# Sums of three neighbours in the even steps of a spectral-gradient kernel, with ScalarE's high parts a step later

## The chip, the cores and the metric

The kernel runs on one NeuronCore of a Trainium2 chip. The metric is the device time of one execution in microseconds (us), and the time of a kernel is the median over its runs. TensorE (PE) multiplies, with weight loads (PEld) beside it; VectorE (DVE) and ScalarE (ACT) do the elementwise work; GpSimd (POOL) makes edge columns and starts some transfers; SyncE (SP) starts the large ones.

## The reference, cut to what matters

The input x has shape 8 x 512 x 512 x 32 (image, row, column, channel), in float32. Two layers:

```
x = x + irfft2(modes 32x32 of rfft2(gn(x)), mixed over channels by W)
x = x + sqrt(grad_x^2 + grad_y^2 + 1e-6),  the gradients taken of avgpool3(gn(x))
```

gn is a group normalisation over two channels and the whole image. The gradients are 3 x 3 Sobel filters (1 0 -1 / 2 0 -2 / 1 0 -1, over 4, and its transpose) over the 3 x 3 mean of the normalised x. Along a row of the image, then, mean and filter together weigh five neighbouring columns: 1 3 4 3 1 for the smoothing direction and 1 1 0 -1 -1 for the difference. Along the column they are a banded matrix, hmat, by which TensorE multiplies.

## The kernel before, in words

`forward_pass` reads x once, takes its statistics and 32 x 32 modes; `modes_pass` mixes the modes; `gradient_pass` does all the rest and takes most of the time. The change touches `gradient_pass` alone.

**Turns, blocks, steps.** There are 16 turns (8 images, left and right half of the columns). A turn has 4 blocks of 128 rows, a block 16 steps, and a step takes 2 channels (GROUP) over 256 columns and some beside them: 1024 steps. Turn 16 (`s.strip`) does the last 16 rows of all images at once, in 2 blocks of 16 steps without the y matmuls. Turn 0 and the last ones are written out; turns 1 to 14 are one loop over n. On VectorE the 64 steps of a turn are written out within it, and the other engines loop over 4 steps (UNROLL).

**A step s, engine by engine.** TensorE makes y of the step from the columns' modes g_t (`y`, L926 and L927, into yps). VectorE adds it to the input (`add_y`, L1072, into x1, a ring of 8) and adds neighbouring columns (`pairs`, L1084, into pr, 518 elements a partition). A float32 matmul is done here on two parts of 32-bit reduced form: ScalarE writes the high part phi (`high_pairs`, L1030), VectorE the rest plo = pr - phi (`low_pairs`, L1080). TensorE applies the filter (`grad`, L958): with pairs as input the first direction has 2 taps and the second 4, each on plo and on phi, 12 matmuls of 512 columns into gps. ScalarE squares both (`squares`, L1024), VectorE adds them (`add_squares`, L1093, into ssum), ScalarE takes the root (`magnitude`, L1016, into mag), and VectorE writes the result over the input (`result`, L1100, into xb), from which SP stores it.

**The order.** It is written out by hand. Every engine walks through the steps, and in step t does the parts of earlier steps, by the lags:

```
LAG_LO, LAG_GRAD, LAG_SQ, LAG_SUM, LAG_MAG, LAG_OUT = 1, 2, 3, 3, 4, 4
```

So VectorE in step t does add_y(t), plo(t-1), pr(t), ssum(t-3), result(t-4); ScalarE does mag(t-4), sq(t-3), phi(t); TensorE does y(t), grad(t-2). pr, phi, plo, sq, ssum, mag and gps have two buffers each, by the step's parity (`s.two`); yps has one. Semaphores named x_done count the steps of each part.

**g for the next turn, and the strip.** Within a turn the engines also make g_t for the next one, one channel in every second step (`spread`, L912 and L913, into the bank mps): ScalarE writes the high part (`high`, L999), VectorE on partitions 64 to 127 the low part (`low`, L1062). In the other steps TensorE makes 16 rows of y for the strip (also into mps), ScalarE copies them (`put_aside`, L1006) and POOL stores them. Ahead of turn 0 all 32 channels of g are made, over four banks. Turn 15 has no `spread`.

**Edges.** At a block's start VectorE waits for POOL's edge columns (`ghosts_of`, L853 to L858), and these for the load of xb. SP loads block k + 2 when block k has been stored (`turn`); in turn 15 it loads the strips instead, and g_t from strip_y.

Of the kernel before, what the change touches and what calls it, by code (L numbers as in the profile page):

```python
# [30 lines left out]
F32 = mybir.dt.float32  # L31
# [20 lines left out]
PAIRS = WB - 1  # L52
ROW0 = [0, 124, 248, 372]
# [570 lines left out]
def gradient_pass(nc, sb, ps, sem, x, out, od, strip_y, ew_hi, ew_lo, eh_hi, eh_lo, hmat, mean1, gscale,  # L624
# [17 lines left out]

    LAG_LO, LAG_GRAD, LAG_SQ, LAG_SUM, LAG_MAG, LAG_OUT = 1, 2, 3, 3, 4, 4
# [4 lines left out]
    with ExitStack() as gr:  # L648
# [4 lines left out]
        pr = sb("pr", [P, 2, PAIRS * GROUP], at=gr)  # L653
        phi = sb("phi", [P, 2, PAIRS * GROUP], F32R, at=gr)
# [7 lines left out]
        mps = ps("mps", [P, 512], gr)  # L662
# [5 lines left out]
        y_done, x1_done, pairs_done = sem("y_done"), sem("x1_done"), sem("pairs_done")  # L668
# [34 lines left out]
        class Step:  # L703


            def __init__(self, n, k, g0, j, lag=0):
# [10 lines left out]
                self.two = (j - lag) % 2  # L717
                self.variant = 2 if self.strip else VARIANT[k]
# [22 lines left out]
        def g_row(part, n, group, ch):  # L741

            return g_t[part, n, bass.ds(group, 1), :, ch].rearrange("p g w -> p (g w)")
# [6 lines left out]
        banks = [mps[:, 0:WB], yps[:, 0, 0:WB], yps[:, 1, 0:WB], gps[0][:, 0, 0:WB]]  # L750

        with nc.Block() as block:
# [152 lines left out]
            def _(pe):  # L905
# [23 lines left out]
                def put_aside(n, i, slot):  # L929
# [3 lines left out]
                    pe.wait_ge(g_lo, (n + 1) * C + (SLOTS * i + slot if spreads(n) else 0))  # L933
                    alone(pe, passed)
                    cols = slice(BLOCKS * P, BLOCKS * P + STRIP)
                    inverse_h(mps[0:STRIP, 0:WB], g_half(n % 2, i, slot), cols).then_inc(strip_done, 1)
# [10 lines left out]
                def grad(s):  # L947
# [16 lines left out]
                for c in range(C):  # L964

                    need(pe, g_lo, c - UNROLL + 1)
                    make_g(0, banks[c % UNROLL], first_modes[:, c].rearrange("r t v -> r (t v)"))

                def turn(n):
                    def emit(k, g0, j):  # L970
                        s = Step(n, k, g0, j)
                        if not s.strip:
                            if k == 0:


                                first = isinstance(n, int) and n == 0
                                pe.wait_ge(g_lo, C if first else n * C + GROUP * (g0 + j + 1))
                            y(s)
# [13 lines left out]
            def _(act):  # L992
                A = nc.scalar

                def high(m, group, ch, src):

                    act.wait_ge(g_ps, m * C + group * GROUP + ch + 1)
                    alone(act, passed)
                    A.activation(g_row(slice(0, P), m % 2, group, ch), src, ACT.Copy).then_inc(g_hi, 1)  # L999

                def put_aside(n, i, slot):
# [4 lines left out]
                    A.activation(aside[:, slot], mps[0:STRIP, 0:WB], ACT.Copy).then_inc(strip_copied, 1)  # L1006
# [25 lines left out]
                with act.Fori(0, C // UNROLL) as i:  # L1032
                    for j in range(UNROLL):
                        high(0, i * (UNROLL // GROUP) + j // GROUP, j % GROUP, banks[j])
# [14 lines left out]
                for k, g0, j in last_steps:  # L1049
                    magnitude(Step(TURNS, k, g0, j, LAG_MAG))  # L1050
                    if j < LAG_SQ:
                        squares(Step(TURNS, k, g0, j, LAG_SQ))

            @block.vector
            def _(dve):
                V = nc.vector

                def low(m, group, ch, src):

                    dve.wait_ge(g_hi, m * C + group * GROUP + ch + 1)  # L1060
                    dst = g_row(slice(RI, P), m % 2, group, ch)
                    V.tensor_tensor(dst, src[RI:P], dst.bitcast(F32), ALU.subtract).then_inc(g_lo, 1)  # L1062
# [11 lines left out]
                def low_pairs(s):  # L1074
# [5 lines left out]
                    V.tensor_tensor(plo[:, s.two], pr[:, s.two], phi[:, s.two].bitcast(F32), ALU.subtract).then_inc(lo_done, 1)  # L1080
# [24 lines left out]
                with dve.Fori(0, C // UNROLL) as i:  # L1105
                    for j in range(UNROLL):
                        low(0, i * (UNROLL // GROUP) + j // GROUP, j % GROUP, banks[j])

                def turn(n):
                    def emit(k, g0, j):  # L1110
# [39 lines left out]
```

## Time and profile before

| | before |
|---|---|
| median of 3 runs | 4824.63 us (4823.76 to 4825.41) |
| profiled execution, its time | 4824.51 us |
| its span | 4822.8 us |
| PE busy | 4431.0 us, 92% |
| DVE busy | 4381.1 us, 91% |
| ACT busy | 2936.5 us, 61% |
| POOL busy | 829.2 us, 17% |
| mean granted TensorE clock | 0.969 of full |

The profile is of one execution. Span counts from the first to the last instruction. Busy is the time in which an engine has at least one record open; records of neighbouring instructions overlap, so the time that one more instruction takes is read from start to start. "Idle before, releaser" is the time in which an engine had no record open, and what ended it; "issue" means that the profile shows nothing that it waited for. Clock is the TensorE clock as granted, where 1.00 is 2.4 GHz.

### The profile page before, as it was taken

Reading aid. Unit: us, or ns where it says so; the run is one execution under the profiler, and the core shown is the slowest. Engines: PE = TensorE matmul, PEld = TensorE weight load, DVE = VectorE, ACT = ScalarE, POOL = GpSimd, SP = SyncE. Lnnn points to the kernel's source line nnn. Section 1 sums busy time; section 2 is a strip of 40 time slices with the busy share of each in tenths; the row PEclk is TensorE's granted clock in tenths of the full one; section 3 lists DMA queues with packets and bytes.
Section 4 is the critical chain, followed back from the end, with each engine's and each line's share of the span. In section 5 each row is a group of like instructions: output and inputs, shape, how many; then the busy total and the mean of one; then the engine's idle time right before and its main releaser. Section 6 shows DMA issues by size and latency. Waiting matters only on the chain.

```text
span 4822.8 us, 92360 instructions
## 1 busy us (share of the span) xinstructions
PE 4431.0 (92%) x23882; PEld 3396.0 (70%) x23882; DVE 4381.1 (91%) x8076; ACT 2936.5 (61%) x4554; POOL 829.2 (17%) x1427
## 2 busy tenths in 40 slices
PE   5888886369999999999999999999999999999984
PEld 2333333258888888888888888888888888888863
DVE  6999997569999999999999999999999999999984
ACT  1221213447777777777777777777777777777763
POOL 2000000012222222222222222222222222222100
PEclk9999997579999999999999999999999999999997
DMA  9999993044554444445454444454544444455465
GB/s 323 364 371 355 367 367 128 0 165 159 167 171 164 158 150 150 150 154 171 163 173 157 150 150 150 155 170 161 176 156 149 150 150 155 164 169 173 181 145 91
DMA packets 143873, 882.87 MB, mean 183 GB/s; under 512 B 25633, under 2 KB 34274, under 8 KB 109570
## 3 DMA queue, kind: packets, MB, share of 16 engines
q1 hardware_dynamic: 110306, 836.42, 49.7%
q0 software_dynamic: 33344, 44.37, 3.7%
q14 instruction: 192, 1.57, 0.1%
q8 instruction: 31, 0.51, 0.0%
HBM read 595.35 MB, written 285.35 MB: 183 GB/s over the span
## 4 chain that ended last, share of the span: by engine, by line
PE 73%; DMA 3%; issue 1%; DVE 1%; ACT 0%; SPq 0%; DVEq 0%; POOL 0%; ACTq 0%; POOLq 0%
PE gps L958 58%; PE yps L926 5%; PE yps L927 5%; DMA xb<-x_dram 2%; PE mps L912 1%; PE mps L913 1%; PE mps L927 1%; PE mps L926 1%; DMA out_dram<-xb 1%; DMA stage<-mixed_modes 1%; DVE x L1072 0%; DMA g_t<-mixed_modes 0%; DVE ssum L1093 0%; DVE xb L1100 0%; ACT g_t L999 0%
## 5 line engine op out<-in xcount | busy, mean ns | idle before, releaser
L958 PE MATMUL gps<-plo,hmat 128*128 128x512 f32 x6336 | 2514.0, 397 | 47.6 <-DVE plo L1080 42.7
L958 PE MATMUL gps<-phi,hmat 128*128 128x512 f32 x6336 | 2502.8, 395 | 0.0
L958 PEld LDWEIGHTS gps<-plo,hmat 128*128 128x128 f32 x6336 | 1196.9, 189 | 300.3 <-DVE plo L1080 50.3
L958 PEld LDWEIGHTS gps<-phi,hmat 128*128 128x128 f32 x6336 | 1196.8, 189 | 235.2
L1030 ACT ACTIVATE phi<-pr 128x518 fp32r<-128x518 f32 x1056 | 674.8, 639 | 1019.2 <-PE gps L958 630.8
L1024 ACT ACTIVATE sq<-gps 128x1024 f32<-128x1024 f32 x1056 | 1062.7, 1006 | 0.0
L1016 ACT ACTIVATE mag<-ssum,eps_t,gscale 128x512 f32<-128x512 f32 x1024 | 824.6, 805 | 57.5 <-issue 51.4
L1072 DVE TENSOR_TENSOR x<-xb,yps 128x520 f32<-128x520 f32 x1024 | 708.2, 692 | 63.3 <-issue 35.7
L1100 DVE SCALAR_TENSOR_TENSOR xb<-x,mean,mag 128x512 f32<-128x512 f32 x1024 | 763.2, 745 | 0.0
L1093 DVE TENSOR_TENSOR ssum<-sq 128x512 f32<-128x512 f32 x1056 | 722.2, 684 | 9.7 <-ACT sq L1024 9.5
L1080 DVE TENSOR_TENSOR plo<-pr,phi 128x518 fp32r<-128x518 f32 x1056 | 729.6, 691 | 0.9 <-ACT phi L1030 0.9
L1084 DVE TENSOR_TENSOR pr<-x 128x518 f32<-128x518 f32 x1056 | 730.3, 692 | 0.0
L313 DVE BATCH_NORM_STATS2 bn<-xa 128x6 f32<-128x256 f32 x2048 | 671.3, 411 | 46.8 <-DMA xa<-x_dram 44.0
L863 POOL DMA_DIRECT2D stage<-mixed_modes x482 | 360.0, 747 | 2011.6 <-POOLq L389 936.3
L250 PE MATMUL zps<-xa,fh_t 128*64 128x512 f32 x2048 | 476.3, 606 | 109.1 <-DMA xa<-x_dram 109.0
L873 POOL DMA_DIRECT2D strip_y<-aside x512 | 273.0, 533 | 1679.4 <-ACT aside L1006 1640.7
L926 PE MATMUL yps<-g_t,eh_lo 128*128 (+1 forms) x2048 | 538.4, 284 | 22.8 <-DVE x L1072 20.7
L927 PE MATMUL yps<-g_t,eh_hi 128*128 (+1 forms) x2048 | 536.1, 283 | 0.0
L250 PEld LDWEIGHTS zps<-xa,fh_t 128*64 128x64 f32 x2048 | 175.3, 138 | 396.0 <-issue 392.1
L926 PEld LDWEIGHTS yps<-g_t,eh_lo 128*128 128x128 f32 x2048 | 385.4, 188 | 41.9 <-issue 28.5
L289 ACT ACTIVATE zs<-zps 128x512 f32<-128x512 f32 x128 | 76.5, 598 | 544.1 <-PE zps L250 544.1
L927 PEld LDWEIGHTS yps<-g_t,eh_hi 128*128 128x128 f32 x2048 | 385.7, 188 | 1.4
(115 smaller groups left out, 2500.2 us busy)
## 6 DMA issues: line engine op xcount, KB each, us to landing
xa<-x_dram SPq DMA_DIRECT2D x128, 2048.0 KB, 11.0
out_dram<-xb SPq DMA_DIRECT2D x128, 1792.0 KB
xb<-x_dram SPq DMA_DIRECT2D x64, 2080.0 KB, 10.7
xb<-x_dram SPq DMA_DIRECT2D x64, 2048.0 KB, 14.0
stage<-mixed_modes POOLq DMA_DIRECT2D x482, 64.0 KB, 2.9
out_dram<-xb SPq DMA_DIRECT2D x96, 192.0 KB
strip_y<-aside POOLq DMA_DIRECT2D x512, 16.2 KB, 2.9
g_t<-strip_y SPq DMA_DIRECT2D x2, 4160.0 KB, 30.6
```

What stands on the lines that cost most here:

```text
L313: last = nc.vector.bn_stats(bn[:, g, i], v[:, :, :, GROUP * g:GROUP * (g + 1)])
L926: T.matmul(dst, eh_lo[:, cols], rhs, start=True, stop=False)
L927: return T.matmul(dst, eh_hi[:, cols], rhs, start=False, stop=True)
L958: last = T.matmul(gps[s.two][:, d], hmat[:, s.variant, m], part[:, s.two, w * GROUP:(w + HALF) * GROUP], start=(i == 0), stop=(i == len(to ...
L1016: A.activation(mag[:, s.two], ssum[:, s.two], ACT.Sqrt, bias=eps_t[:], scale=scale).then_inc(mag_done, 1)
L1024: A.activation(sq[:, s.two], gps[s.two][:], ACT.Square).then_inc(sq_done, 1)
L1030: A.activation(phi[:, s.two], pr[:, s.two], ACT.Copy).then_inc(hi_done, 1)
L1072: V.tensor_tensor(dst, src, y, ALU.add).then_inc(x1_done, 1)
L1080: V.tensor_tensor(plo[:, s.two], pr[:, s.two], phi[:, s.two].bitcast(F32), ALU.subtract).then_inc(lo_done, 1)
L1084: V.tensor_tensor(pr[:, s.two], x1[:, s.ring, 0:PAIRS * GROUP], x1[:, s.ring, GROUP:WB * GROUP], ALU.add).then_inc(pairs_done, 1)
L1093: V.tensor_tensor(ssum[:, s.two], sq[:, s.two, 0], sq[:, s.two, 1], ALU.add).then_inc(sum_done, 1)
L1100: V.scalar_tensor_tensor(dst, x1[:, s.ring, 2 * GROUP:(2 + HALF) * GROUP].rearrange("p (w c) -> p w c", c=GROUP), s.of_group(mean1, strip_ ...
```

## The change

**Threes.** In even steps (KIND "r") the filter's input is the sum of three neighbouring columns instead of two: then the first direction has 2 taps and the second 3, so 10 matmuls instead of 12. Odd steps (KIND "p") stay as they were. The sum of three is made on VectorE in two operations. `pairs` now writes, into a new tile `even`, the sums x[1]+x[2], x[3]+x[4] and so on: 129 sums of 2 channels, 258 elements. `threes` adds to each such sum the outer neighbour on its left, and again the one on its right, which gives two adjacent sums of three: 516 elements, into pr. It comes behind `add_squares`.

**ScalarE's order.** phi(t-1), sq(t-3), mag(t-4) in step t, where it was mag(t-4), sq(t-3), phi(t).

**g for two channels.** mps has two banks, one per channel. `high` and `low` wait for both channels and do them in one instruction, every fourth step. Ahead of turn 0 the banks are mps and yps, two channels each.

```diff
+THREES = WB - 2
+EVENS = THREES // 2
+KIND = "rp"
+TAPS = {"p": ([(0, 0), (1, 3)], [(2, 0), (3, 1), (3, 2), (2, 3)]),
+        "r": ([(0, 0), (1, 2)], [(2, 0), (3, 1), (2, 2)])}
+WIDTH = {"p": PAIRS * GROUP, "r": THREES * GROUP}
...
+    LAG_HI = 1
     LAG_LO, LAG_GRAD, LAG_SQ, LAG_SUM, LAG_MAG, LAG_OUT = 1, 2, 3, 3, 4, 4
...
+        even = sb("even", [P, EVENS * GROUP], at=gr)
...
-        mps = ps("mps", [P, 512], gr)
+        mps = ps("mps", [P, GROUP, 512], gr)
...
-        banks = [mps[:, 0:WB], yps[:, 0, 0:WB], yps[:, 1, 0:WB], gps[0][:, 0, 0:WB]]
+        banks = [mps, yps]
...
-                    pe.wait_ge(g_lo, (n + 1) * C + SLOTS * i + slot)
+                    pe.wait_ge(g_lo, (n + 1) * GROUPS + i)
                     pe.wait_ge(strip_copied, n * C + SLOTS * i + slot + 1)
                     alone(pe, passed)
-                    make_g(n + 1, mps[:, 0:WB], stage[:, slot].rearrange("r t v -> r (t v)"))
+                    make_g(n + 1, mps[:, slot, 0:WB], stage[:, slot].rearrange("r t v -> r (t v)"))
...
-                    taps = [[(0, 0), (1, 3)], [(2, 0), (3, 1), (3, 2), (2, 3)]]
                     for d in range(2):
-                        todo = [(m, w, part) for m, w in taps[d] for part in (plo, phi)]
+                        todo = [(m, w, part) for m, w in TAPS[s.kind][d] for part in (plo, phi)]
...
-                def high(m, group, ch, src):
+                def high(m, group, src):
-                    act.wait_ge(g_ps, m * C + group * GROUP + ch + 1)
+                    act.wait_ge(g_ps, m * C + group * GROUP + GROUP)
                     alone(act, passed)
-                    A.activation(g_row(slice(0, P), m % 2, group, ch), src, ACT.Copy).then_inc(g_hi, 1)
+                    A.activation(g_pair(slice(0, P), m % 2, group), src[:, :, 0:WB], ACT.Copy).then_inc(g_hi, 1)
...
                 def high_pairs(s):
+                    if not s.exists:
+                        return
                     act.wait_ge(pairs_done, s.number + 1)
                     need(act, grad_done, s.number - 1)
-                    A.activation(phi[:, s.two], pr[:, s.two], ACT.Copy).then_inc(hi_done, 1)
+                    A.activation(phi[:, s.two, s.wide], pr[:, s.two, s.wide], ACT.Copy).then_inc(hi_done, 1)
...
+                        high_pairs(Step(n, k, g0, j, LAG_HI))
+                        squares(Step(n, k, g0, j, LAG_SQ))
                         magnitude(Step(n, k, g0, j, LAG_MAG))
-                        squares(Step(n, k, g0, j, LAG_SQ))
-                        high_pairs(Step(n, k, g0, j))
                         i = k * PER + g0 // UNROLL
-                        if spreads(n, j):
-                            high(n + 1, i, j // 2, mps[:, 0:WB])
+                        if spreads(n, j) and j // 2 == GROUP - 1:
+                            high(n + 1, i, mps)
...
                 def pairs(s):
                     dve.wait_ge(x1_done, s.number + 1)
-                    V.tensor_tensor(pr[:, s.two], x1[:, s.ring, 0:PAIRS * GROUP],
-                                    x1[:, s.ring, GROUP:WB * GROUP], ALU.add).then_inc(pairs_done, 1)
+                    x = x1[:, s.ring]
+                    if s.kind == "p":
+                        V.tensor_tensor(pr[:, s.two], x[:, 0:PAIRS * GROUP], x[:, GROUP:WB * GROUP], ALU.add
+                                        ).then_inc(pairs_done, 1)
+                        return
+                    odd = x[:, GROUP:GROUP + THREES * GROUP].rearrange("p (k h c) -> p k h c", h=2, c=GROUP)
+                    V.tensor_tensor(even[:].rearrange("p (k c) -> p k c", c=GROUP), odd[:, :, 0], odd[:, :, 1], ALU.add
+                                    ).then_inc(even_done, 1)
+
+                def threes(s):
+                    if s.kind == "p":
+                        return
+                    dve.wait_ge(even_done, s.pair + 1)
+                    x = x1[:, s.ring]
+                    outer = bass.AP(x.tensor, x.offset, [list(x.ap[0]), [2 * GROUP, EVENS], [3 * GROUP, 2], [1, GROUP]])
+                    inner = even[:].rearrange("p (k c) -> p k c", c=GROUP)[:, :, None, :].to_broadcast([P, EVENS, 2, GROUP])
+                    V.tensor_tensor(pr[:, s.two, s.wide].rearrange("p (k h c) -> p k h c", h=2, c=GROUP), inner, outer,
+                                    ALU.add).then_inc(pairs_done, 1)
...
                         add_squares(Step(n, k, g0, j, LAG_SUM))
+                        threes(Step(n, k, g0, j))
                         result(Step(n, k, g0, j, LAG_OUT))
-                        if spreads(n, j):
-                            low(n + 1, k * PER + g0 // UNROLL, j // 2, mps[:, 0:WB])
+                        if spreads(n, j) and j // 2 == GROUP - 1:
+                            low(n + 1, k * PER + g0 // UNROLL, mps)
```

Line numbers in the changed kernel are higher by 8 to 34. Three places of the order, each with the semaphores that an instruction waits for. First VectorE in the loop over turns, an even step amid a block, before; x is `add_y`'s output, and the last row is `result`:

```order
L1072 TENSOR_TENSOR x<-xb,yps 128x520 [waits y_done]
L1080 TENSOR_TENSOR plo<-pr,phi 128x518 [waits grad_done,hi_done]
L1084 TENSOR_TENSOR pr<-x 128x518 [waits x1_done]
L1093 TENSOR_TENSOR ssum<-sq 128x512 [waits mag_done,sq_done]
L1100 ISA [waits mag_done]
L1100 SCALAR_TENSOR_TENSOR xb<-x,mean,mag 128x256x2
```

The same step in the changed kernel:

```order
L1086 TENSOR_TENSOR x<-xb,yps 128x520 [waits y_done]
L1094 TENSOR_TENSOR plo<-pr,phi 128x518 [waits grad_done,hi_done]
L1107 TENSOR_TENSOR even<-x 128x258 [waits x1_done]
L1126 TENSOR_TENSOR ssum<-sq 128x512 [waits mag_done,sq_done]
L1113 REGISTER_ALU
L1117 TENSOR_TENSOR pr<-even,x 128x516 [waits even_done]
L1133 ISA [waits mag_done]
L1133 SCALAR_TENSOR_TENSOR xb<-x,mean,mag 128x256x2
```

pr has moved behind ssum, and `even` stands in its old place; VectorE has one operation more. Second, ScalarE in the loop over four steps, from a step with `high` to the next one's phi, before (aside is the strip's copy, g_t `high`'s output):

```order
L1016 ACTIVATE mag<-ssum,eps_t,gscale 128x512
L1024 ACTIVATE sq<-gps 128x1024 [waits sum_done,grad_done]
L1027 REGISTER_ALU
L1030 ACTIVATE phi<-pr 128x518 [waits grad_done,pairs_done]
L997 REGISTER_ALU
L999 ISA [waits g_ps]
L999 ACTIVATE g_t<-mps 128x260
```

The same stretch, the fourth of the four steps, in the changed kernel:

```order
L1042 ACTIVATE phi<-pr 128x516 [waits grad_done,pairs_done]
L1034 ACTIVATE sq<-gps 128x1024 [waits sum_done,grad_done]
L1026 ISA [waits sum_done,out_done]
L1026 ACTIVATE mag<-ssum,eps_t,gscale 128x512
L1007 REGISTER_ALU
L1009 ISA [waits g_ps]
L1009 ACTIVATE g_t<-mps 128x2x260
```

phi is the first of the step instead of the third, it is that of the step before (516 elements in an odd step), and g_t comes behind mag with both channels. Third, VectorE at the end of that fourth step, before and now:

```order
L1100 SCALAR_TENSOR_TENSOR xb<-x,mean,mag 128x256x2
L1060 REGISTER_ALU
L1062 ISA [waits g_hi]
L1062 TENSOR_TENSOR g_t<-mps,g_t 64x260
L1068 REGISTER_ALU
L1072 TENSOR_TENSOR x<-xb,yps 128x520 [waits y_done]
```

```order
L1133 SCALAR_TENSOR_TENSOR xb<-x,mean,mag 128x256x2
L1074 REGISTER_ALU
L1076 ISA [waits g_hi]
L1076 TENSOR_TENSOR g_t<-mps,g_t 64x2x260
L1082 REGISTER_ALU
L1086 TENSOR_TENSOR x<-xb,yps 128x520 [waits y_done]
```

`low` keeps its place, but has twice the elements and stands in every fourth step instead of every second.

## Rows read from the trace of the kernel before

**Rows 1.** Page, part 1: busy us (share of the span) and instructions of each engine
```profile
PE 4431.0 (92%) x23882; PEld 3396.0 (70%) x23882; DVE 4381.1 (91%) x8076; ACT 2936.5 (61%) x4554; POOL 829.2 (17%) x1427
```

**Rows 2.** Windows: stretch, busy us of PE, PEld, DVE, ACT, POOL, granted clock, DMA
```profile
2500.00:2900.00 400.00, 396.87 (x2030) 329.46 (x2029) 377.72 (x621) 289.13 (x452) 90.96 (x155) 1.00 0.46 157
...
4680.00:4700.00 20.00, 19.56 (x80) 14.23 (x79) 20.00 (x34) 15.38 (x20) 0.00 (x0) 1.00 1.11 271
```

**Rows 3.** Timeline, PE, two steps: start us, duration us, engine, line, operation
```profile
2503.68 0.40 PE L958 MATMUL gps<-plo,hmat 128*128 128x512 f32 x1
...
2506.46 0.28 PE L912 MATMUL mps<-ew_lo,stage 128*128 x1
...
2507.18 0.39 PE L958 MATMUL gps<-plo,hmat 128*128 128x512 f32 x1
...
2510.67 0.39 PE L958 MATMUL gps<-plo,hmat 128*128 128x512 f32 x1
```

**Rows 4.** Timeline, DVE, two steps amid a turn
```profile
2515.26 0.69 DVE L1072 TENSOR_TENSOR x<-xb,yps 128x520 f32<-128x520 f32 x1
2515.87 0.69 DVE L1080 TENSOR_TENSOR plo<-pr,phi 128x518 fp32r<-128x518 f32 x1
...
2518.35 0.69 DVE L1072 TENSOR_TENSOR x<-xb,yps 128x520 f32<-128x520 f32 x1
...
2521.84 0.43 DVE L1062 TENSOR_TENSOR g_t<-mps,g_t 64x260 f32 x1 [0.32 <-ACT g_t L999]
2522.30 0.70 DVE L1072 TENSOR_TENSOR x<-xb,yps 128x520 f32<-128x520 f32 x1
```

**Rows 5.** Timeline, DVE, the first two steps of a turn
```profile
2836.15 0.70 DVE L1072 TENSOR_TENSOR x<-xb,yps 128x520 f32<-128x520 f32 x1 [2.71 <-issue]
...
2839.25 0.69 DVE L1072 TENSOR_TENSOR x<-xb,yps 128x520 f32<-128x520 f32 x1
...
2841.67 0.74 DVE L1100 SCALAR_TENSOR_TENSOR xb<-x,mean,mag 128x512 f32<-128x512 f32 x1
2842.45 0.43 DVE L1062 TENSOR_TENSOR g_t<-mps,g_t 64x260 f32 x1
2842.91 0.70 DVE L1072 TENSOR_TENSOR x<-xb,yps 128x520 f32<-128x520 f32 x1
```

**Rows 6.** Timeline, DVE: in the forward pass; the first and the last `low` ahead of turn 0
```profile
299.92 10.20 DVE L313 BATCH_NORM_STATS2 bn<-xa 128x6 f32<-128x256 f32 x31
...
1005.78 0.43 DVE L1062 TENSOR_TENSOR g_t<-mps,g_t 64x260 f32 x1 [25.41 <-ACT g_t L999]
...
1019.79 0.42 DVE L1062 TENSOR_TENSOR g_t<-gps,g_t 64x260 f32 x1
```

**Rows 7.** Lines by form, 2000 to 3000 us: the three ScalarE operations of a step
```profile
L1024 ACT ACTIVATE sq<-gps 128x1024 f32<-128x1024 f32 x282 | 283.9, 1007 | 0.0
L1016 ACT ACTIVATE mag<-ssum,eps_t,gscale 128x512 f32<-128x512 f32 x283 | 228.0, 806 | 17.3 <-issue 15.8 <-DVE xb L1100 0.3
...
L1030 ACT ACTIVATE phi<-pr 128x518 fp32r<-128x518 f32 x282 | 180.2, 639 | 260.7 <-PE gps L958 160.9 <-DVE pr L1084 99.8
```

**Rows 8.** Timeline, DVE: first steps of turn 0, of turn 15's blocks, of the strips
```profile
1021.19 0.70 DVE L1072 TENSOR_TENSOR x<-xb,yps 128x520 f32<-128x520 f32 x1 [0.98 <-PE yps L927]
...
4423.53 0.69 DVE L1072 TENSOR_TENSOR x<-xb,yps 128x520 f32<-128x520 f32 x1
...
4476.93 0.70 DVE L1072 TENSOR_TENSOR x<-xb,yps 128x520 f32<-128x520 f32 x1
...
4532.77 0.69 DVE L1072 TENSOR_TENSOR x<-xb,yps 128x520 f32<-128x520 f32 x1 [1.63 <-POOL xb L858]
...
4655.44 0.70 DVE L1072 TENSOR_TENSOR x<-xb,g_t 128x520 f32<-128x520 f32 x1 [11.35 <-POOL xb L858]
4658.54 0.69 DVE L1072 TENSOR_TENSOR x<-xb,g_t 128x520 f32<-128x520 f32 x1
...
4737.84 0.70 DVE L1072 TENSOR_TENSOR x<-xb,g_t 128x520 f32<-128x520 f32 x1 [31.77 <-POOL xb L858]
```

More of the change, by code:

```diff
@@ L717, in __init__ @@
                 self.two = (j - lag) % 2
+                self.pair = n * (STEPS // 2) + k * (GROUPS // 2) + g0 // 2 + (j - lag) // 2
+                self.kind, self.wide = KIND[self.two], slice(0, WIDTH[KIND[self.two]])
                 self.variant = 2 if self.strip else VARIANT[k]
@@ L738, in gradient_pass, with g_pair @@
         first_modes = g_t[:, 1].rearrange("p g w c -> p (g w c)")[:, 0:C * P].rearrange("p (c t v) -> p c t v", c=C, t=2)
-        def g_row(part, n, group, ch):
-            return g_t[part, n, bass.ds(group, 1), :, ch].rearrange("p g w -> p (g w)")
+        def g_pair(part, n, group):
+            return g_t[part, n, bass.ds(group, 1)].rearrange("p g w c -> p (g c) w")
         def g_half(n, group, part):
@@ L976, in emit @@
                                 first = isinstance(n, int) and n == 0
-                                pe.wait_ge(g_lo, C if first else n * C + GROUP * (g0 + j + 1))
+                                pe.wait_ge(g_lo, GROUPS if first else n * GROUPS + g0 + j + 1)
                             y(s)
@@ L1005, in put_aside @@
                     need(act, strip_out[slot], 16 * (n * ROUNDS + i))
[L1006 removed]
+                    A.activation(aside[:, slot], mps[0:STRIP, slot, 0:WB], ACT.Copy).then_inc(strip_copied, 1)
                 def magnitude(s):
@@ L1026, in high_pairs @@
                 def high_pairs(s):
+                    if not s.exists:
+                        return
                     act.wait_ge(pairs_done, s.number + 1)
                     need(act, grad_done, s.number - 1)
-                    A.activation(phi[:, s.two], pr[:, s.two], ACT.Copy).then_inc(hi_done, 1)
-                with act.Fori(0, C // UNROLL) as i:
-                    for j in range(UNROLL):
-                        high(0, i * (UNROLL // GROUP) + j // GROUP, j % GROUP, banks[j])
+                    A.activation(phi[:, s.two, s.wide], pr[:, s.two, s.wide], ACT.Copy).then_inc(hi_done, 1)
+                with act.Fori(0, GROUPS // 2) as i:
+                    for j in range(2):
+                        high(0, i * 2 + j, banks[j])
                 def turn(n):
                     def emit(k, g0, j):
+                        high_pairs(Step(n, k, g0, j, LAG_HI))
+                        squares(Step(n, k, g0, j, LAG_SQ))
                         magnitude(Step(n, k, g0, j, LAG_MAG))
-                        squares(Step(n, k, g0, j, LAG_SQ))
-                        high_pairs(Step(n, k, g0, j))
                         i = k * PER + g0 // UNROLL
-                        if spreads(n, j):
-                            high(n + 1, i, j // 2, mps[:, 0:WB])
+                        if spreads(n, j) and j // 2 == GROUP - 1:
+                            high(n + 1, i, mps)
                         if asides(n, j):
@@ L1049, in _ @@
                 for k, g0, j in last_steps:
-                    magnitude(Step(TURNS, k, g0, j, LAG_MAG))
+                    if j < LAG_HI:
+                        high_pairs(Step(TURNS, k, g0, j, LAG_HI))
                     if j < LAG_SQ:
                         squares(Step(TURNS, k, g0, j, LAG_SQ))
+                    magnitude(Step(TURNS, k, g0, j, LAG_MAG))
             @block.vector
@@ L1056, in _, with low @@
                 V = nc.vector
[L1058 to L1062, printed above, removed]
+                def low(m, group, src):
+                    dve.wait_ge(g_hi, m * GROUPS + group + 1)
+                    dst = g_pair(slice(RI, P), m % 2, group)
+                    V.tensor_tensor(dst, src[RI:P, :, 0:WB], dst.bitcast(F32), ALU.subtract).then_inc(g_lo, 1)
                 def add_y(s):
@@ L1079, in low_pairs @@
                     need(dve, grad_done, s.number - 1)
-                    V.tensor_tensor(plo[:, s.two], pr[:, s.two], phi[:, s.two].bitcast(F32), ALU.subtract).then_inc(lo_done, 1)
+                    V.tensor_tensor(plo[:, s.two, s.wide], pr[:, s.two, s.wide], phi[:, s.two, s.wide].bitcast(F32),
+                                    ALU.subtract).then_inc(lo_done, 1)
                 def pairs(s):
                     dve.wait_ge(x1_done, s.number + 1)
-                    V.tensor_tensor(pr[:, s.two], x1[:, s.ring, 0:PAIRS * GROUP],
-                                    x1[:, s.ring, GROUP:WB * GROUP], ALU.add).then_inc(pairs_done, 1)
+                    x = x1[:, s.ring]
[15 more added lines that the diff above has]
+                                    ALU.add).then_inc(pairs_done, 1)
                 def add_squares(s):
@@ L1103, in result @@
                                            ALU.add, ALU.add).then_inc(out_done, 1)
-                with dve.Fori(0, C // UNROLL) as i:
-                    for j in range(UNROLL):
-                        low(0, i * (UNROLL // GROUP) + j // GROUP, j % GROUP, banks[j])
+                with dve.Fori(0, GROUPS // 2) as i:
+                    for j in range(2):
+                        low(0, i * 2 + j, banks[j])
                 def turn(n):
```

11 lines of the change are left out of this document (6 added, 5 removed).

## Prediction

> **What bounds the kernel now.** I read the page's busy shares first. TensorE is busy 92% of the span and VectorE 91% [rows 1], too close to tell which one waits. The windows then show the gradient pass amid a turn: of 400 us TensorE works 396.9 at a granted clock of 1.00, VectorE 377.7, ScalarE 289.1 [rows 2]. So TensorE sets the pace there, and VectorE follows closely. Busy shares hide how closely, because records overlap; I therefore went to start times.
>
> TensorE: twelve gradient matmuls from 2503.68 to 2506.46 are 0.232 us each; the two matmuls for g and the four for y behind them take 0.72 together (to 2507.18); two steps, from 2503.68 to 2510.67, take 6.99 us [rows 3]. Records of 0.40 us overlap, so the price of a matmul is 0.232, not 0.40. VectorE sees the same two steps as 7.04 us (2515.26 to 2522.30), and sits idle 0.32 us in them, before `low`, until ScalarE has written g_t [rows 4]. Its records of 0.69 us start 0.61 apart.
>
> How fast VectorE could go shows where it is behind: at the loop's branch between turns it stands still 2.71 us, then catches up. Its first step then takes 3.10 us (2836.15 to 2839.25), the second, with `low`, 3.66 (to 2842.91), with no idle time: 6.76 us for two steps [rows 5]. That is VectorE's own price, 0.28 below the 7.04 of today. Taking work from TensorE can therefore gain at most these 0.28 us per two steps unless VectorE gets lighter too, and the change makes VectorE heavier.
>
> **The change, part by part.** Prices per two steps (one even, one odd).
>
> *TensorE.* An even step has five taps instead of six, each on plo and phi: two matmuls less, 2 x 0.232 = 0.46 us. TensorE's own price falls from 6.99 to 6.53. What was the bound is now clearly below VectorE's 6.76.
>
> *`even`, the new VectorE operation.* It adds 258 elements a partition, once per even step; `pr` itself stays, with 516 elements. No row shows such an addition. From above: a record for 518 elements is 0.69 us and one for 260 is 0.43 [rows 4], so 1.0 ns an element, and if nothing of it overlapped its neighbour it would cost its whole record, 0.43. From below: VectorE's statistics over 256 elements, 31 in 10.20 us, start (10.20 - 0.41)/30 = 0.33 apart [rows 6]. The nearest rows are the additions of 518 and 520 elements, 0.61 from start to start [rows 4], less 260 elements at 1.0 ns: 0.35. I take 0.34. A gain is excluded, since the operation comes on top of the others. It waits for nothing (x1 is two operations back), and `threes` waits for it across add_squares, 0.60 us long, while its record needs 0.43.
>
> *`low` for two channels.* Today one such operation per two steps takes 3.66 - 3.10 = 0.56 us although it has only 260 elements: the scalar_tensor_tensor ahead of it finishes first (0.78 us to the start of `low`, where `x` follows after 0.66), and `x` starts 0.46 after it, past its 0.43 [rows 4, 5]. The Trainium skill (VectorE: DVE Perf Modes, "Two Vector instructions with no wait between them") says that an instruction whose tiles start in another quadrant of partitions is held until all before it have finished; `low` starts at partition 64, and the rows agree. Now it comes once in four steps with 520 elements: 0.56 + 0.26 = 0.82, or 0.41 per two steps, 0.15 less. Its wait for ScalarE (0.32 today, [rows 4]) goes: in the new order ScalarE's `high` comes behind magnitude, which VectorE's `result` needs anyway, and the 0.6 us of `high` lie beside the 0.75 of `result`.
>
> *VectorE's new price*: 6.76 - 0.56 + 0.41 + 0.34 = 6.95 us, against TensorE's 6.53. VectorE becomes the bound, and two steps fall only from 7.04 to 6.95.
>
> *ScalarE's order.* The high parts of a step are taken one step later, as first thing, then squares, then magnitude. Cost zero, under this cover: ScalarE works 289.1 of 400 us, 5.1 in two steps of 7.04 [rows 2], most of it phi 0.64, squares 1.01 and magnitude 0.81 [rows 7], and that grows by nothing. `pr` of an even step ends 0.58 us before VectorE's next step begins (`result` still follows it), phi takes 0.64, and plo comes 0.61 into that step, so phi is there 0.5 early. Squares end 1.1 us into the step and are wanted at 1.8; magnitude ends at 1.9 and is wanted at 2.4. Today's 161 us of waiting for gps ahead of phi [rows 7] had to go for `high` to come in time. Without this cover plo would wait, and with it TensorE and everything behind it.
>
> *The whole.* Fifteen turns, 480 pairs of steps, last from 1021.19 to 4423.53, 3402.3 us [rows 8]. Now: 480 x 6.95 = 3336.0, and 13 branches between turns at 2.71 - 0.03 = 2.68 us each, 34.8. Today VectorE has half of such a branch back within a block, from its 0.28 of slack; as the bound it gets nothing back. Sum 3370.8: **31.5 us less**. In turn 15, which has no `low`, the first block takes 8 x (2 x 3.10 + 0.34) = 52.3 us instead of 53.4 (to 4476.93): **1.1 less**; the second and the last wait at their ends for loads and ghost columns that are counted from an earlier block's end (idle 1.63 at 4532.77, 11.35 at 4655.44 [rows 8]), so what they gain is waited away. The strips run at 3.10 us a step, VectorE alone without idle (4655.44 to 4658.54, [rows 8]), with TensorE at 12 x 0.232 = 2.8: two matmuls less help nothing there and `even` costs 0.34 in every second step. The first strip block lies beside a transfer of which 31.77 us is waited for; only its first four steps, from which that transfer's store is released, count, and the second block in full: 10 x 0.34 = **3.4 more**. The first g's (32 `low` in 14.4 us, 1005.78 to 1020.21, [rows 6]) become 16 with fewer buffers in flight, about 1.0 us each: **2 more**. Sum: -31.5 - 1.1 + 3.4 + 2 = -27 us. From the profiled execution's 4824.5, which is 0.1 below the median of the runs shown, this gives **4798 us**.
>
> **The clock.** TensorE would now idle some 0.4 us in 7. In the strips it does so today, 2.8 of 3.10 us, and the granted clock there is 1.00 [rows 2]. I cost it at nothing.
>
> **Rivals.**
> *1: the new addition costs its whole record.* Then pairs cost 0.09 more: 480 + 8 + 10 times 0.09 is 45 us, giving 4843: slower. The point from which it decides is an `even` of 0.34 + 27/498 = 0.39 us. For it: the operation is short, its patterns have runs of two elements, and no row shows an addition this small among others. Against it: the statistics row at 0.33, and xb is read in runs of two elements today at the same 0.61. The Trainium skill (VectorE: DVE Perf Modes, "The DRAIN you can't avoid") says that the next operation doesn't start until the pipe is empty and advises fewer operations; by that this rival would hold. The trace's records start 0.08 before the last one's end, so here it doesn't. Chance 0.20.
> *2: ScalarE is late.* If phi came so late that plo waits 0.2 us in each even step, pairs cost 7.15: 480 x 0.2 = 96 more, 4894. Against it the half microsecond of slack above; for it that two chained waits (pr to phi, phi to plo) now stand within one step. 0.08.
> *3: TensorE stays the bound and the full gain arrives.* VectorE's additions would have to vanish: 480 x 0.46 = 221 less, 4604. The strips at 3.10 without idle speak against it: VectorE has no such room. 0.02.
> *4: no change.* VectorE's price comes out at 7.0, from an `even` near 0.37 and a `low` near 0.85: 4824. 0.06.
>
> **How the numbers follow.** My forecast has 0.64. About 0.2% (10 us) is what a measurement of this kernel tells from no change. Forecast and rival 3 lie under it: faster 0.66. Rival 4 and the lower edge of rival 1: same 0.12. Rival 1's rest and rival 2: slower 0.22. The range: below, an `even` of 0.33 and a `low` 0.03 cheaper per pair take 15 us, and strips hidden altogether 5: 4778. Above it reaches over rival 1: 4845. Rivals 2 and 3, 0.10, stay outside, and some of the unforeseen.
>
> **What would show it.** Amid a turn VectorE has no idle time, x starts 6.95 us apart per two steps, TensorE's windows show it at about 94% of its price with waits ahead of gps on plo; `even` starts 0.34 before ssum; plo never waits for phi; `low` follows result after 0.78 and takes 0.70 with no wait. Idle time ahead of plo, or an `even` over 0.39 from start to start, would make me wrong.

## The result, and the profile after

| | before | after |
|---|---|---|
| median | 4824.19 us (4 runs) | 4790.27 us (4 runs, 4787.97 to 4791.35) |
| ratio | | 0.993, 95% interval 0.9913 to 0.9948 |
| profiled execution, its span | 4824.51, 4822.8 us | 4787.97, 4786.2 us |

The change makes the kernel faster by 34 us, 0.7%. The forecast was 4798 us, 27 less. The median of before has moved by 0.4 us, since a fourth run was added beside those of the changed kernel. The size of the gain is less sure than its sign: in its 26 later runs, beside the experiments, the kernel before takes 4818 us, 6 less than here, and the changed kernel was not run beside them; against 4818 its 4790 would be 28 us less. No run of before is under 4813, and none of the changed kernel over 4792.

The page of the changed kernel, parts 1 and 4 (the chain of work that ended last), against [rows 1]:

```profile
PE 4304.1 (90%) x22826; PEld 3190.5 (67%) x22826; DVE 4490.2 (94%) x8348; ACT 2933.5 (61%) x4298; POOL 898.0 (19%) x1427
...
DVE 34%; PE 19%; issue 16%; DMA 5%; ACT 2%; POOL 1%; DVEq 1%; POOLq 0%; ACTq 0%; SPq 0%
```

Part 4 of the page of the kernel before:

```profile
PE 73%; DMA 3%; issue 1%; DVE 1%; ACT 0%; SPq 0%; DVEq 0%; POOL 0%; ACTq 0%; POOLq 0%
```

TensorE has 127 us less to do and VectorE 109 more, and the chain, which was TensorE's for 73% of the span, now runs mostly over VectorE: 34%, with 19% for TensorE and 16% in which nothing shows what the engine waited for. The windows amid a turn, as in [rows 2] (busy us of PE, PEld, DVE, ACT, POOL, then the granted clock):

```profile
2500.00:2900.00 400.00, 387.56 (x1936) 311.21 (x1936) 393.41 (x655) 291.25 (x427) 102.58 (x156) 0.99 0.49 162
```

VectorE is busy 393 of 400 us and TensorE 388: VectorE is now the busier one, which fits a bound that has changed sides; the experiments show it. The prices are read from start to start. Four steps of VectorE's timeline, the counterpart of [rows 4]:

```profile
2499.90 0.69 DVE L1094 TENSOR_TENSOR plo<-pr,phi 128x518 fp32r<-128x518 f32 x1
2500.51 0.42 DVE L1107 TENSOR_TENSOR even<-x 128x258 f32<-128x258 f32 x1
2500.85 0.69 DVE L1126 TENSOR_TENSOR ssum<-sq 128x512 f32<-128x512 f32 x1
2501.45 0.69 DVE L1117 TENSOR_TENSOR pr<-even,x 128x516 f32<-128x516 f32 x1
2502.06 0.75 DVE L1133 SCALAR_TENSOR_TENSOR xb<-x,mean,mag 128x512 f32<-128x512 f32 x1
2502.72 0.69 DVE L1086 TENSOR_TENSOR x<-xb,yps 128x520 f32<-128x520 f32 x1
...
2505.80 0.69 DVE L1086 TENSOR_TENSOR x<-xb,yps 128x520 f32<-128x520 f32 x1
...
2509.23 0.68 DVE L1086 TENSOR_TENSOR x<-xb,yps 128x520 f32<-128x520 f32 x1
...
2511.65 0.74 DVE L1133 SCALAR_TENSOR_TENSOR xb<-x,mean,mag 128x512 f32<-128x512 f32 x1
2512.43 0.70 DVE L1076 TENSOR_TENSOR g_t<-mps,g_t 64x520 f32 x1
2513.16 0.70 DVE L1086 TENSOR_TENSOR x<-xb,yps 128x520 f32<-128x520 f32 x1
```

`even` has a record of 0.42 us and takes 0.34. An odd step without `low` takes 3.08 us (2502.72 to 2505.80), an even one 3.43 (to 2509.23), the fourth, with `low`, 3.93 (to 2513.16). No row has idle time in front. Two steps are 6.93 us on the mean, against 7.04 in [rows 4] (7.03 on the mean of a block) and 6.95 forecast.

### The profile page after: what moved, and what is told of

The parts are those of the page before. It is cut to its first block, busy times and chain, and to the rows that moved or that the text cites. A ratio compares the mean times of both kernels' runs of the same rounds, so it can differ in the third digit from the quotient of the medians.

```text
span 4786.2 us, 89036 instructions
## 1 busy us (share of the span) xinstructions
PE 4304.1 (90%) x22826; PEld 3190.5 (67%) x22826; DVE 4490.2 (94%) x8348; ACT 2933.5 (61%) x4298; POOL 898.0 (19%) x1427
## 4 chain that ended last, share of the span: by engine, by line
DVE 34%; PE 19%; issue 16%; DMA 5%; ACT 2%; POOL 1%; DVEq 1%; POOLq 0%; ACTq 0%; SPq 0%
PE gps L967 14%; DVE x L1086 8%; DVE xb L1133 7%; DVE pr L1117 5%; DVE pr L1101 4%; DVE even L1107 3%; DVE g_t L1076 3%; DVE ssum L1126 3%; DMA xb<-x_dram 2%; DMA stage<-mixed_modes 2%; PE yps L936 2%; PE yps L937 1%; DVE plo L1094 1%; DMA out_dram<-xb 1%; POOL xb L868 1%
## 5 line engine op out<-in xcount | busy, mean ns | idle before, releaser
L967 PE MATMUL gps<-plo,hmat 128*128 128x512 f32 x5808 | 2310.8, 398 | 55.7 <-DVE plo L1094 52.8
L967 PE MATMUL gps<-phi,hmat 128*128 128x512 f32 x5808 | 2305.3, 397 | 0.0
L967 PEld LDWEIGHTS gps<-plo,hmat 128*128 128x128 f32 x5808 | 1100.2, 189 | 286.4 <-DVE plo L1094 58.2
L967 PEld LDWEIGHTS gps<-phi,hmat 128*128 128x128 f32 x5808 | 1099.7, 189 | 214.0
L1042 ACT ACTIVATE phi<-pr 128x516 fp32r<-128x516 f32 (+1 forms) x1056 | 670.6, 635 | 853.6 <-DVE pr L1117 765.8
L1094 DVE TENSOR_TENSOR plo<-pr,phi 128x516 fp32r<-128x516 f32 (+1 forms) x1056 | 726.4, 688 | 2.3 <-ACT phi L1042 2.3
L936 PE MATMUL yps<-g_t,eh_lo 128*128 (+1 forms) x2048 | 564.9, 297 | 95.3 <-DVE x L1086 84.5
L1101 DVE TENSOR_TENSOR pr<-x 128x518 f32<-128x518 f32 x528 | 363.5, 688 | 0.0
```

The lines of the kernel that those rows point to most:

```text
L936: T.matmul(dst, eh_lo[:, cols], rhs, start=True, stop=False)
L967: last = T.matmul(gps[s.two][:, d], hmat[:, s.variant, m], part[:, s.two, w * GROUP:(w + HALF) * GROUP], start=(i == 0), stop=(i == len(to ...
L1042: A.activation(phi[:, s.two, s.wide], pr[:, s.two, s.wide], ACT.Copy).then_inc(hi_done, 1)
L1094: V.tensor_tensor(plo[:, s.two, s.wide], pr[:, s.two, s.wide], phi[:, s.two, s.wide].bitcast(F32), ALU.subtract).then_inc(lo_done, 1)
```

## The experiments

Eight kernels. The kernel before was run again beside them: 4818.2 us (15 runs) beside e1, e2, e3 and e6, 4818.5 (11) beside e4, e5, e7 and e9. The ratios below are to those. The changed kernel has only its own four runs, 4790.3 us, or 0.993 by ratio. Differences to it are given by time; by ratio they come out some 6 us larger where a kernel is slower, and as much smaller where it is faster.

**e1: g for two channels alone.** The changed kernel, less the threes and the new order:

```diff
-KIND = "rp"
+KIND = "pp"
...
-                        high_pairs(Step(n, k, g0, j, LAG_HI))
-                        squares(Step(n, k, g0, j, LAG_SQ))
                         magnitude(Step(n, k, g0, j, LAG_MAG))
+                        squares(Step(n, k, g0, j, LAG_SQ))
+                        high_pairs(Step(n, k, g0, j))
...
```

> Pairs in all steps and ScalarE's order as before; only g is made for two channels at once. Theory (TensorE was the bound before, VectorE 0.28 us per two steps behind): nothing is gained amid a turn, 7.03 us per two steps stay; the first g's with two bank pairs in place of four single banks cost some 8 us more, as in the changed kernel's trace. About 4831 us. Rival (VectorE was the bound, and its lighter low is where the gain came from): 480 x 0.15 = 72 us less, about 4755.

Measured: 4830.95 us, 1.0024 (1.0015 to 1.0033). The theory's number, in part by luck: the theory counts 7 us more than before, and against the runs beside it the kernel takes 13 more. Amid a turn the theory holds: a block takes 56.1 us, as before (56.2). VectorE has less to do and waits in turn: the idle time before its fourth step's `low` is 0.75 us and more. The first g's cost 8.5 us, as in the changed kernel. Turns 0 to 14 take 6.8 us more by spans, where the theory has nothing: behind 7 of the 13 branches the first block takes 57.3 us instead of 55.5, with TensorE's matmuls at the lower clock (see the last section). Making VectorE lighter is worth nothing while TensorE is the bound.

**e2: the threes and the new order, g one channel at a time.** The third part of the change undone: mps one bank, `high` and `low` per channel in every second step, four single banks ahead of turn 0.

```diff
-                        if spreads(n, j) and j // 2 == GROUP - 1:
-                            low(n + 1, k * PER + g0 // UNROLL, mps)
+                        if spreads(n, j):
+                            low(n + 1, k * PER + g0 // UNROLL, j // 2, mps[:, 0:WB])
```

> The changed kernel with g one channel at a time again (four single banks ahead of turn 0). Theory (VectorE is the bound; even costs 0.34 and low 0.56 without a wait): 6.76 + 0.34 = 7.09 us per two steps, with 13 gaps at the branch of about 2 us: some 3429 us for turns 0 to 14 against 3402 before, less 7 in the last turn and the strips: about 4843, slower than before. Rival (the threes alone bring the gain, g for two channels nothing): 4790 or less.

Measured: 4880.24 us, 1.0123 (1.0107 to 1.0138): slower than before, as the theory has it, but by 37 us more than its number. Amid a turn the price is right: steps of 3.43 and 3.66, 7.09 for two. The rest is lost behind the branch between turns. ScalarE, TensorE and VectorE there (timeline, the first operations of a turn):

```profile
1938.26 0.64 ACT L1041 ACTIVATE phi<-pr 128x518 fp32r<-128x518 f32 x1 [3.37 <-issue]
...
1940.60 1.02 ACT L1033 ACTIVATE sq<-gps 128x1024 f32<-128x1024 f32 x1 [1.71 <-issue]
...
1941.68 0.80 PE L967 MATMUL gps<-plo,hmat 128*128 128x512 f32 x1 [1.79 <-ACT sq L1033]
1941.74 0.69 DVE L1125 TENSOR_TENSOR ssum<-sq 128x512 f32<-128x512 f32 x1 [1.70 <-ACT sq L1033]
```

ScalarE stands still a second time, 1.71 us between phi and the squares, for nothing that the profile shows; TensorE and VectorE wait for the squares, TensorE's next matmuls are 0.43 apart instead of 0.23 (granted clock 0.50, so 1.2 instead of 2.4 GHz), and VectorE waits another 1.32 us for g_t in the next step.

**e6: the new order alone.** The kernel before with ScalarE's order and lag of the change (the order's diff of e1 read backwards, pairs in all steps, g one channel at a time).

> The kernel before with ScalarE's new order alone. Theory (TensorE is the bound at 6.99 to 7.03 us per two steps): the wait ahead of low shrinks or goes, and the time stays within 5 us of 4824; the gap of VectorE at the branch between turns stays near 2.7 us only if low still waits there. Rival (the order itself gains): 4800 or less.

Measured: 4847.86 us, 1.0059 (1.0045 to 1.0073). Neither theory: nothing is gained, and 30 us are lost. Amid a turn blocks take 56.1 us, as before (56.2), and the wait ahead of `low` does not go: 145 us over turns 0 to 14, against 136 before. The first block behind a branch takes 58 to 59.7 us instead of 55.4 (56.7 in one turn of 13), by the same second gap as in e2:

```profile
1927.52 0.64 ACT L1041 ACTIVATE phi<-pr 128x518 fp32r<-128x518 f32 x1 [3.37 <-PE gps L967]
1929.87 1.02 ACT L1033 ACTIVATE sq<-gps 128x1024 f32<-128x1024 f32 x1 [1.71 <-issue]
```

In the changed kernel ScalarE has one gap at the branch and not the second. e2 and e6 have in common the new order and `high` in every second step; what in ScalarE's program makes the gap was not tried and stays open.

**e3: the threes and g for two channels, in ScalarE's old order.** The order's part of e1's diff, with KIND "rp".

> The changed kernel with ScalarE's order of before (magnitude, squares, phi of the same step). Theory (VectorE is the bound and ScalarE has 1.4 us of room in two steps): squares come just before add_squares wants them, high just after result; waits of 0 to 0.1 us per two steps, 4790 to 4840. Rival (the order is what lets VectorE run without a wait): 0.3 us or more per two steps, 4930 or more.

Measured: 4910.16 us, 1.0185 (1.0171 to 1.0199). The theory falls. The time lies between the two ranges: VectorE waits, as the rival has it, but 0.23 us per two steps and not 0.3. From ScalarE's and VectorE's timelines:

```profile
2509.63 0.69 DVE L1115 TENSOR_TENSOR pr<-even,x 128x516 f32<-128x516 f32 x1
...
2510.43 0.64 ACT L1042 ACTIVATE phi<-pr 128x516 fp32r<-128x516 f32 x1 [2.31 <-DVE pr L1115]
...
2511.95 1.00 ACT L1034 ACTIVATE sq<-gps 128x1024 f32<-128x1024 f32 x1
...
2512.98 0.69 DVE L1124 TENSOR_TENSOR ssum<-sq 128x512 f32<-128x512 f32 x1 [0.18 <-ACT sq L1034]
```

With pr of an even step made behind ssum, phi of the same step holds ScalarE for 2.31 us; aside (0.27 us from start to start), magnitude and squares queue behind it, and VectorE waits for the squares in the next, odd step, which takes 3.35 us in most cases instead of 3.08, and 4.12 instead of 3.93 in the fourth. That is 0.46 per four steps, 240 x 0.46 = 110 us; the gap at the branch is 0.6 us longer, 13 times, 8 us. Together 118 of the 120 us between e3 and the changed kernel. The expectation had left aside out; what these 0.27 us alone are worth was not tried.

**e4: the new addition twice.**

```diff
+        even2 = sb("even2", [P, EVENS * GROUP], at=gr)
...
-                    V.tensor_tensor(even[:].rearrange("p (k c) -> p k c", c=GROUP), odd[:, :, 0], odd[:, :, 1], ALU.add
-                                    ).then_inc(even_done, 1)
+                    for t in (even2, even):
+                        V.tensor_tensor(t[:].rearrange("p (k c) -> p k c", c=GROUP), odd[:, :, 0], odd[:, :, 1], ALU.add
+                                        ).then_inc(even_done, 1)
...
-                    dve.wait_ge(even_done, s.pair + 1)
+                    dve.wait_ge(even_done, 2 * (s.pair + 1))
```

> The changed kernel, with the sums for even made a second time into another tile (same result). Theory (VectorE is the bound and the operation costs 0.34 us from start to start): 480 + 24 + 10 even steps on the path at 0.34 each, 175 us more, about 4965. Rivals: TensorE or ScalarE is the bound and hides it, 4800 or less; or it costs its whole record of 0.42, about 5005.

Measured: 4949.85 us, 1.0276 (1.0261 to 1.029), 160 us more than the changed kernel. The even step goes from 3.43 to 3.77, 0.34 for one more operation; two records lie in one row of 0.76 us, not 0.84:

```profile
2082.59 0.76 DVE L1109 TENSOR_TENSOR even<-x 128x258 f32<-128x258 f32 x2
2083.27 0.68 DVE L1128 TENSOR_TENSOR ssum<-sq 128x512 f32<-128x512 f32 x1
```

480 x 0.34 = 163: amid the turns all of it is on the path. The rivals (hidden, or priced by the record) fall. The number is 15 lower than expected. By spans, turn 15 and the strips give 10 of the 12 us that were counted for them, but turns 0 to 14 only 151 of 163. Of what is lacking, some 9 us are losses of the changed kernel behind the branch and in single blocks (13 us, see below), of which e4 has 4, and 2 are shorter gaps at the branch, 1.58 us on the mean instead of 1.76.

**e5: two matmuls less in every step.** The last tap of the second direction is left out, so this kernel doesn't compute the whole gradient.

```diff
-TAPS = {"p": ([(0, 0), (1, 3)], [(2, 0), (3, 1), (3, 2), (2, 3)]),
-        "r": ([(0, 0), (1, 2)], [(2, 0), (3, 1), (2, 2)])}
+TAPS = {"p": ([(0, 0), (1, 3)], [(2, 0), (3, 1), (3, 2)]),
+        "r": ([(0, 0), (1, 2)], [(2, 0), (3, 1)])}
```

> The changed kernel without the last tap of the second direction in every step: two matmuls less per step, so that part of the gradient is left out. Theory (VectorE is the bound with 0.4 us of room for TensorE in two steps): 0.93 us less of TensorE per two steps bring nothing amid a turn, only the 10 us or so that TensorE still costs behind the branch between turns: 4778 to 4790. Rival (TensorE is still half of the bound): 4700 or less.

Measured: 4789.1 us, 0.9935 (0.9922 to 0.9948), against the changed kernel's 4790.3 and 0.993: 0.93 us less of TensorE in two steps is worth nothing that these runs can tell. Steps are 3.43, 3.09, 3.42 and 3.93 as before it.

**e7: threes in every fourth step only, pairs in the strips.** If VectorE's 13.87 us per four steps are 0.8 above TensorE's 13.06, half of the threes is too many:

```diff
-KIND = "rp"
+KIND = "rppp"
...
-                self.kind, self.wide = KIND[self.two], slice(0, WIDTH[KIND[self.two]])
+                self.kind = "p" if self.strip else KIND[(j - lag) % 4]
+                self.wide = slice(0, WIDTH[self.kind])
```

> The changed kernel with sums of three in every fourth step only, pairs in the other three and in the strips. Theory by prices: VectorE 3.43 + 3 x 3.09 + 0.84 = 13.55 us per four steps, TensorE 7.00 + 6.53 = 13.53, against 13.87 now: both bounds meet, some 0.05 to 0.15 for their collisions, 240 x 0.2 = 48 us less and 3 in the strips: about 4740. Rival (two engines equally loaded wait for each other, as phi, plo and squares go back and forth): 13.9 or more, 4790 or more.

Measured: 4722.48 us, 0.9801 (0.9788 to 0.9813). Its windows amid a turn:

```profile
1800.00:2200.00 400.00, 396.48 (x2043) 329.19 (x2042) 392.44 (x642) 296.67 (x436) 108.14 (x159) 1.00 0.48 160
```

Both engines are nearly full, and they hardly hinder each other. VectorE's x, four steps apart:

```profile
2031.79 0.70 DVE L1087 TENSOR_TENSOR x<-xb,yps 128x520 f32<-128x520 f32 x1
...
2045.41 0.69 DVE L1087 TENSOR_TENSOR x<-xb,yps 128x520 f32<-128x520 f32 x1
```

They are 3.44, 3.08, 3.09 and 4.01 us long: 13.62, where the prices say 13.55. Most blocks take 54.2 to 54.4 us instead of 55.5, the second of turns 1 to 14 up to 56.2. The gain over the changed kernel is 68 us by time and some 62 by ratio, where 51 were expected: 240 x 0.28 = 67 amid the turns instead of 48, less 9 at the branch, where VectorE's gap is 2.5 us again.

**e9: the same, with the first g's over four bank pairs.**

```diff
-        banks = [mps, yps]
+        banks = [mps, yps, gps[0], gps[1]]
...
-                    need(pe, g_lo, group - 1)
-                    make_g(0, banks[group % 2][:, ch, 0:WB], first_modes[:, c].rearrange("r t v -> r (t v)"))
+                    need(pe, g_lo, group - 3)
+                    make_g(0, banks[group % 4][:, ch, 0:WB], first_modes[:, c].rearrange("r t v -> r (t v)"))
...
```

> The same with the first g's made over four bank pairs (mps, yps and both gps) instead of two. Theory: the first g's are then bound by low at about 0.74 us a pair instead of 1.49: 12 us less than with every fourth step alone, about 4728. Rival (they are bound by TensorE at its lower clock, 0.86 us a pair, or hidden behind the first load): 0 to 10 us less.

Measured: 4710.49 us, 0.9778 (0.9766 to 0.9791), 12 us less than e7. Most `low` now come 0.62 us after one another, where 0.74 was expected, and the first x at 1013.96 instead of 1027.99. This version beats the kernel before by 2.2%, and the changed one by 1.5% by ratio.

## Why the prediction was right, step by step

**The bound changes sides: right.** e5 (less of TensorE, nothing gained), e4 (more of VectorE, paid in full) and e1 (less of VectorE under the old bound, nothing gained) show it from three sides.

**The prices: right.** `even` 0.34 as taken, from an interval of 0.33 to 0.43; `low` for two channels 3.93 - 3.08 = 0.85 per four steps, 0.82 forecast; two steps 6.93 against 6.95. Rival 1, that the addition costs its whole record, is out by the 0.34 of the changed kernel and of e4: the next operation starts 0.08 us before the record's end. The prediction took the Trainium skill (VectorE: DVE Perf Modes, "The DRAIN you can't avoid") to speak for this rival. That paragraph ends by saying that a next operation that is not held starts earlier; the trace agrees, by the same 0.08.

**The wait ahead of `low`: gone, but not for the reason given.** Over turns 0 to 14 VectorE waits there 136 us before and 9 us in the changed kernel. The prediction has ScalarE's order remove the wait. e6 has the new order, with TensorE as the bound, and waits 145 us; e3 has the old order, with VectorE as the bound, and waits 8. So the wait went because VectorE became the bound, which leaves ScalarE the time to be early.

**The cover for ScalarE's order: right, and more needed than I said.** In the step that starts at 2502.72 phi ends 0.43 us before plo starts (0.5 forecast), squares end 1.08 into the step and magnitude 1.78 (1.1 and 1.9 forecast):

```profile
2502.25 0.64 ACT L1042 ACTIVATE phi<-pr 128x516 fp32r<-128x516 f32 x1 [1.74 <-DVE pr L1117]
```

plo waits for phi once in the whole span (2.3 us, in turn 15). e3 shows what the order is worth beside the threes, 120 us: without it the change would have been 1.9% slower than before. What waits then is ssum, for the squares, and not plo, as the prediction has it.

**The clock: right amid a turn, wrong behind the branch.** The prediction costs the clock at nothing. Amid a turn, where by the prices TensorE has 0.4 us to spare in 7, the window above shows 0.99 with a branch in it, as good as forecast. Behind 9 of 13 branches it fell, which costs some 8 us (last section).

**The whole: right in sum, by terms that miss in both directions.** By spans, from 4822.8 to 4786.2, 36.6 us less, where the steps said 27:

| stretch | forecast | measured |
|---|---|---|
| start to first x of turn 0 | +2 | +8.1 |
| turns 0 to 14 | -31.5 | -37.8 |
| turn 15 | -1.1 | -3.4 |
| strips and end | +3.4 | -3.4 |

That the sum is 9 us off by spans, and 7 by medians, is partly luck, since misses of 6 us and more stand against each other.

VectorE's rows at these borders, as in [rows 8]:

```profile
1029.29 0.70 DVE L1086 TENSOR_TENSOR x<-xb,yps 128x520 f32<-128x520 f32 x1 [1.47 <-PE yps L937]
...
4393.79 0.70 DVE L1086 TENSOR_TENSOR x<-xb,yps 128x520 f32<-128x520 f32 x1
...
4445.99 0.68 DVE L1086 TENSOR_TENSOR x<-xb,yps 128x520 f32<-128x520 f32 x1
...
4500.22 0.70 DVE L1086 TENSOR_TENSOR x<-xb,yps 128x520 f32<-128x520 f32 x1 [2.08 <-POOL xb L868]
4622.27 0.70 DVE L1086 TENSOR_TENSOR x<-xb,g_t 128x520 f32<-128x520 f32 x1 [15.42 <-POOL xb L868]
4700.90 0.70 DVE L1086 TENSOR_TENSOR x<-xb,g_t 128x520 f32<-128x520 f32 x1 [26.39 <-POOL xb L868]
```

*The first g's.* I took 1.0 us a pair and it is 1.49. With two bank pairs the chain of four matmuls, `high` and `low` can't overlap far, and the matmuls are at 1.2 GHz: the granted clock is 0.50 from 1006 to 1026, where before, with four banks, it was 0.87 (1006 to 1020). The prediction has no word on the clock of this stretch.

```profile
1008.32 0.70 DVE L1076 TENSOR_TENSOR g_t<-mps,g_t 64x520 f32 x1 [1.41 <-ACT g_t L1009]
1009.21 0.70 DVE L1076 TENSOR_TENSOR g_t<-yps,g_t 64x520 f32 x1 [0.18 <-ACT g_t L1009]
1011.30 0.70 DVE L1076 TENSOR_TENSOR g_t<-mps,g_t 64x520 f32 x1 [1.39 <-ACT g_t L1009]
```

e9 gives it back, with four bank pairs and a granted clock of 0.94 (1003 to 1012).

*Turns 0 to 14.* 480 x 6.935 is 3328.8, 7 less than forecast. The gap at the branch is 1.76 us on the mean and not 2.68, 12 less in 13 turns; why, is in the last section. 13 came on top that I had not counted: behind 9 branches TensorE is slow (0.84 each, 7.6 together), in 25 of 60 blocks one ssum, which runs beside GpSimd's instructions for the edge columns, has a longer record and the next x comes 0.08 late (2), and in 6 turns the second block is 0.3 to 0.9 longer (3.4), for a cause not looked for.

*Turn 15.* The first block takes 52.2 us, 1.2 less, where 1.1 was forecast. The second takes 54.2 instead of 55.8: its wait at the end grew only from 1.63 to 2.08 us, and did not swallow what it gained. The third, which the prediction left out, has no wait at its end and gains 0.6.

*The strips.* The store and load ahead of the second strip block set its start, and that is 82.4 us from the first before and 78.6 after. In e1 to e7 and e9, in this order, it is 80.4, 77.3, 78.4, 78.0, 81.9, 77.6, 79.0 and 78.5, without an order by what the kernels do: e5 has the same work on VectorE as the changed kernel and is 3.3 us longer. So these 4 us look like scatter of transfers, which the medians (34 us) need not have. In the second block the additions cost what was forecast, 8 x 0.34 = 2.7, but from its first x to VectorE's end it is only 0.2 us longer (59.3 before, 59.5 after). The new order took back the rest, by shorter waits for the squares at the block's start and end: without the threes it takes 57.5 us in e6 and 59.6 in e1, which has the old order; with them 59.5 in e2 and 62.2 in e3. The prediction gave the order no effect in the strips.

## What to carry to other kernels

When two engines are both above 90% busy, price each by start-to-start times of its own, best where it is catching up after a stall; their difference, here 0.28 us of 7, is all that relieving the one can bring, and a trade between them pays until the two prices meet (e7: half the trade brought nearly three times the gain). A part of a change that brings nothing alone, or even costs (e1, e6), can be what the whole stands on (e2, e3), so parts have to be taken out of the whole as well as tried alone. A wait that goes away with a change need not have gone by the part that was meant to remove it; a kernel with that part alone tells (e6). Here a new result that is made late in a step had to be taken up at the head of the next step by the engine behind, or it held what stood behind it in that engine's order (e3).

## What the runs showed of the hardware

**The gap at the branch between turns is counted from the last wait.** VectorE idles behind the last `low` of a turn for 2.71 us before, 2.42 in e1, 2.40 in e3, and 1.72 in the changed kernel. ScalarE's `high`, for which that `low` waits, with `low` and the x behind it, in e1 and in the changed kernel:

```profile
1930.30 0.61 ACT L1009 ACTIVATE g_t<-mps 128x520 f32 x1
...
1931.05 0.70 DVE L1074 TENSOR_TENSOR g_t<-mps,g_t 64x520 f32 x1 [0.75 <-ACT g_t L1009]
1934.17 0.69 DVE L1084 TENSOR_TENSOR x<-xb,yps 128x520 f32<-128x520 f32 x1 [2.42 <-issue]
```

```profile
2594.16 0.65 ACT L1009 ACTIVATE g_t<-mps 128x520 f32 x1
...
2595.66 0.70 DVE L1076 TENSOR_TENSOR g_t<-mps,g_t 64x520 f32 x1
2598.09 0.70 DVE L1086 TENSOR_TENSOR x<-xb,yps 128x520 f32<-128x520 f32 x1 [1.72 <-issue]
```

Where `low` waited, x comes 3.12 us after `low`'s start (1931.05 to 1934.17), whether `low` takes 0.70 or 0.43 us (3.15 before, by [rows 5] and a `low` that started at 2833.00). In the changed kernel `high` had ended 0.85 us before `low` started, and x comes 2.43 after `low`'s start. Counted from `high`'s end the two are alike, 3.26 us in e1 and 3.28 in the changed kernel. So it is in the other kernels: at all 13 branches of nine kernels x comes 3.2 to 3.6 us after the end of `high`, also in e2, where it comes only 2.1 to 2.3 after `low`'s start; e5 has 3.5 to 3.7 at most of its branches. This fits a branch that takes a fixed time from when VectorE's last wait is over, with what is already queued worked off meanwhile; it was read from the traces and not tried by itself. It would also be why the gap shrank below the forecast 2.68: as the bound, VectorE comes to `low` late, when the wait is long over.

**An idle stretch at the branch can cost TensorE its clock.** Behind the branch shown above, in the changed kernel, TensorE had idled 2.15 us, then:

```profile
2599.71 0.63 PE L967 MATMUL gps<-plo,hmat 128*128 128x512 f32 x1
2600.14 0.63 PE L967 MATMUL gps<-phi,hmat 128*128 128x512 f32 x1
...
2603.30 0.40 PE L967 MATMUL gps<-phi,hmat 128*128 128x512 f32 x1
2603.53 0.40 PE L967 MATMUL gps<-plo,hmat 128*128 128x512 f32 x1
```

The first gradient matmuls are 0.43 apart, at a granted clock of 0.50 (2599.7 to 2602.5), from the ninth on 0.23 at 1.00, and `low` waits 0.56 us at 2612.09. It happens behind 9 of the 13 branches, after idle times of 2.1 to 2.4 us; at the other four they were 2.1 to 2.2. Before, after 1.5 to 1.8 us, the matmuls were 0.23 apart at once at all 13. In e1, after 1.7 to 1.9, they were slow at 7 of 13. So the length of the idle time alone doesn't decide it, and what does was not tried.
